# Building x1 and combining the experts on GpSimd instead of VectorE in an LSTM–RNN–experts–LSTM kernel

### What is the reference?

```python
x = x + LSTM(x, h0=cond)          # L0: z = x_t @ Wx + b + h @ Wh; i, f, o = sigmoid; g = tanh; c = f*c + i*g; h = o*tanh(c)
x = x + RNN(x, h0=cond)           # L1: h = tanh(x_t @ Wx + b + h @ Wh)
x = x + experts(x, cond)          # L2: 4 gated experts (2 of them for 2/3 of the tokens) and one shared one:
                                  #     y_e = gelu(x @ w1_e + b1_e) @ w2_e + b2_e; out = sum_e w[b, e] * mask[e, t] * y_e + shared
x = x + LSTM(x, h0=cond)          # L3
return x                          # the gate's w comes from means of x over all tokens: it is known only after L1's last token
```

### Which lines change?

The two additions that make a half block of x1, and the combining of the experts for blocks 1 to 7, move from VectorE's program to GpSimd's. GpSimd first scales h into a new tile h_whole (one instruction of one input), then adds it to x1, then adds the RNN's h: three instructions for each half block in place of two. The combining keeps its instructions; GpSimd runs those of a block one after the other as soon as the experts' y have been loaded, while VectorE had one at the end of each step. VectorE waits before it writes h over a half block that GpSimd has not taken yet, and before it takes x2 into the output. The combining of block 0, between the loops, stays on VectorE.

```diff
+        h_whole = sb("h_whole", [P, HALF_BLOCK * COLS])
...
+            def h_taken(step, slot):
+                if slot % HALF_BLOCK == 0 and BLOCK <= step <= T + HALF_BLOCK:
+                    dve.wait_ge(x1_part, (step - BLOCK) // HALF_BLOCK + 1)
+
             def lstm_step(step, slot, rnn):
+                h_taken(step, slot)
...
-            def start_x1(c, half):
-                of_block, tokens = piece(c, half)
-                dve.wait_ge(h_parts, PARTS * HALVES * tokens.stop)
-                nc.vector.scalar_tensor_tensor(x1[:, tokens].rearrange(flat), h_seq[:, of_block].rearrange(flat),
-                                               1 / H_SCALE, x1[:, tokens].rearrange(flat), ALU.mult,
-                                               ALU.add).then_inc(x1_part, 1)
-            def end_x1(c, half):
-                of_block, tokens = piece(c, half)
-                dve.wait_ge(x1_part, 2 * c + half + 1)
-                dve.wait_ge(rnn_tanh, tokens.stop)
-                nc.vector.tensor_tensor(x1[:, tokens].rearrange(flat), x1[:, tokens].rearrange(flat),
-                                        rnn_h[:, c % 2, of_block].rearrange(flat), ALU.add).then_inc(x1_ready, 1)
...
-                if lstm and slot == HALF_BLOCK:
-                    start_x1(n, 0)
-                if lstm and slot == HALF_BLOCK + RNN_LAG:
-                    end_x1(n, 0)
...
-                if lstm and slot == BLOCK - 1 and not last_block:
-                    start_x1(n, 1)
-                if slot == RNN_LAG and n > 0:
-                    end_x1(n - 1, 1)
...
-            start_x1(BLOCKS - 1, 1)
-            end_x1(BLOCKS - 1, 1)
...
             def take_x3(n, a, b_):
+                if 0 < n:
+                    dve.wait_ge(x2_op, combined_before(n + 1))
...
-                    if 0 <= slot - COMBINE_SLOT < COMBINE_OPS[n + 1]:
-                        combine(dve, n + 1, slot - COMBINE_SLOT)
...
         @block.gpsimd
         def _(pool):
             nc.gpsimd.memset(ones[:], 1.0).then_inc(consts, 1)
+            def start_x1(c, half):
+                of_block, tokens = piece(c, half)
+                pool.wait_ge(h_parts, PARTS * HALVES * tokens.stop)
+                if 2 * c + half > 0:
+                    pool.wait_ge(x1_part, 2 * c + half)
+                nc.gpsimd.tensor_scalar(h_whole[:], h_seq[:, of_block].rearrange(flat), 1 / H_SCALE, None,
+                                        ALU.mult).then_inc(x1_part, 1)
+            def end_x1(c, half):
+                of_block, tokens = piece(c, half)
+                of_x = x1[:, tokens].rearrange(flat)
+                pool.wait_ge(x1_part, 2 * c + half + 1)
+                nc.gpsimd.tensor_tensor(of_x, of_x, h_whole[:], ALU.add).then_inc(x1_added, 1)
+                pool.wait_ge(x1_added, 2 * c + half + 1)
+                pool.wait_ge(rnn_tanh, tokens.stop)
+                nc.gpsimd.tensor_tensor(of_x, of_x, rnn_h[:, c % 2, of_block].rearrange(flat),
+                                        ALU.add).then_inc(x1_ready, 1)
+            def combine(n, i):
...
+                if i % 2 == 0:
+                    pool.wait_ge(y_loaded[e], 16 * stores_before(e, n + 1))
+                if i > 0:
+                    pool.wait_ge(x2_op, done)
+                if e == E:
+                    nc.gpsimd.tensor_tensor(acc, base, y_back[E].rearrange(flat), ALU.add).then_inc(x2_op, 1)
+                elif i % 2 == 0:
+                    nc.gpsimd.tensor_tensor(part[:, a:b_].rearrange(flat), y_back[e][:, a:b_].rearrange(flat),
+                                            wb[:, e, None, :].to_broadcast([P, HALVES * (b_ - a), B]),
+                                            ALU.mult).then_inc(x2_op, 1)
+                else:
+                    nc.gpsimd.tensor_tensor(acc, base, part[:, a:b_].rearrange(flat), ALU.add).then_inc(x2_op, 1)
+
+            for c in range(BLOCKS):
+                for half in range(2):
+                    pool.wait_ge(xT_ready, HALVES * (c + 1))
+                    start_x1(c, half)
+                    end_x1(c, half)
+            pool.wait_ge(x2_first, HALVES)
+            pool.wait_ge(wb_ready, 1)
+            for n in range(1, BLOCKS):
+                if n == 2:
+                    pool.wait_ge(mid_dve, 2)
+                if n > 2:
+                    pool.wait_ge(xz_ready, FILLS * (n - 2))
+                if n > 1:
+                    pool.wait_ge(x3_ready, 2 * (n - 1))
+                for i in range(COMBINE_OPS[n]):
+                    combine(n, i)
```

More of the change, by code:

```diff
@@ L427, in cond_residual_kernel @@
             sem(n) for n in ("rnn_z_ready", "rnn_zs_ready", "rnn_tanh", "rnn_h1_ready", "rnn_h_ready"))
-        x1_part, sum_part = sem("x1_part"), sem("sum_part")
+        x1_part, x1_added, sum_part = sem("x1_part"), sem("x1_added"), sem("sum_part")
         x1_ready, up_done, hid_ready = sem("x1_ready"), sem("up_done"), sem("hid_ready")
@@ L501, in combined_before @@
             return sum(COMBINE_OPS[:n])
[L503 to L524, removed]
         @block.sync
@@ L1775, in _, with piece @@
             nc.gpsimd.memset(ones[:], 1.0).then_inc(consts, 1)
+            def piece(c, half):
+                a = half * HALF_BLOCK
+                return slice(a, a + HALF_BLOCK), slice(c * BLOCK + a, c * BLOCK + a + HALF_BLOCK)
+            flat = "p t h b -> p (t h b)"
+            def start_x1(c, half):
[5 more added lines that the diff above has]
+                                        ALU.mult).then_inc(x1_part, 1)
@@ new lines, in combine @@
+            def combine(n, i):
+                flat = "p t h b -> p (t h) b"
+                done = combined_before(n) + i
+                e = ACTIVE[n][i // 2]
+                a, b_ = served(n, e)
+                assert e < E or i == COMBINE_OPS[n] - 1
+                acc = x2[:, n % 2, a:b_].rearrange(flat)
+                base = x1[:, n * BLOCK + a:n * BLOCK + b_].rearrange(flat) if i < 2 else acc
+                if i % 2 == 0:
[10 more added lines that the diff above has]
+                    nc.gpsimd.tensor_tensor(acc, base, part[:, a:b_].rearrange(flat), ALU.add).then_inc(x2_op, 1)
```

### What did one profiled run look like?

How to read it: one execution, slowest core, us unless ns; L and a number is a source line. 1 busy time by engine, 2 the same in 40 slices (tenths; PEclk the granted TensorE clock), 3 DMA queues, 4 the chain that set the end, 5 groups by cost and what they waited for, 6 DMA issues and landing times.

```text
span 1340.0 us, 57645 instructions
## 1 busy us (share of the span) xinstructions
PE 1246.3 (93%) x22971; PEld 1091.3 (81%) x22971; DVE 1103.1 (82%) x8254; ACT 739.7 (55%) x2910; POOL 0.4 (0%) x5
## 2 busy tenths in 40 slices
PE   9999999999999999999999999999999999976433
PEld 8888888888988898888888888888888888865432
DVE  5888878888888888888978878888887888878775
ACT  4766655656655666655545454555555555453442
POOL 0000000000000000000000000000000000000000
PEclk8999989999999999999999999999999999976555
DMA  5364110010100101010111010100102010010000
GB/s 167 116 211 159 66 66 11 11 51 19 50 11 11 50 19 50 11 43 11 39 44 41 14 62 10 42 26 11 49 11 65 10 45 31 10 57 3 10 2 10
DMA packets 28602, 57.76 MB, mean 43 GB/s; under 512 B 3160, under 2 KB 12972, under 8 KB 27564
## 3 DMA queue, kind: packets, MB, share of 16 engines
q1 hardware_dynamic: 28180, 54.03, 12.1%
q10 hardware_dynamic: 152, 0.04, 0.0%
HBM read 34.67 MB, written 19.40 MB: 40 GB/s over the span
## 4 chain that ended last, share of the span: by engine, by line
PE 75%; DVE 17%; ACT 4%; issue 1%; DVEq 0%; ACTq 0%
PE z_half L648 29%; PE up L648 18%; PE down L648 18%; PE z_rnn L648 7%; PE bulk L648 4%; DVE prod L1324 3%; DVE cell L1330 2%; ACT cell L1027 2%; DVE zs L1318 2%; DVE h L1346 2%; DVE h_seq L1341 2%; DVE o_scaled L1335 2%; DVE h L1342 1%; ACT z_half L1046 1%; DVE rnn_zs L1374 1%
## 5 line engine op out<-in xcount | busy, mean ns | idle before, releaser
L648 PEld LDWEIGHTS z_half<-h,wh 128*128 128x128 f16 x16320 | 450.2, 97 | 182.3 <-DVE h L1346 160.7
L648 PE MATMUL z_half<-h,wh 128*128 128x16 f16 x16320 | 492.0, 170 | 82.6 <-DVE h L1346 80.6
L1027 ACT ACTIVATE cell<-zs 128x32 f32<-128x32 f32 x1020 | 215.4, 229 | 363.0 <-DVE zs L1318 362.3
L648 PE MATMUL up<-x,up_w 128*128 128x256 f32 (+1 forms) x1352 | 319.2, 361 | 0.2 <-ACT hid L1089 0.2
L648 PE MATMUL down<-hid,down_w 128*128 128x256 f32 (+1 forms) x1350 | 316.0, 359 | 0.3 <-ACT y L1079 0.3
L1318 DVE TENSOR_REDUCE zs<-z_half 128x32 f32<-128x64 f32 x1020 | 212.9, 224 | 120.0 <-PE z_half L648 113.7
L1061 ACT ACTIVATE tanh_c<-cell 128x8 f32<-128x8 f32 x1024 | 213.5, 209 | 167.9 <-DVE cell L1330 127.7
L648 PEld LDWEIGHTS up<-x,up_w 128*128 128x128 f32 x1352 | 230.9, 191 | 21.8 <-ACT hid L1089 0.4
L648 PEld LDWEIGHTS down<-hid,down_w 128*128 128x128 f32 x1350 | 228.4, 190 | 21.1 <-issue 0.3
L1324 DVE SCALAR_TENSOR_TENSOR prod<-cell 128x16 f32<-128x16 f32 x1024 | 175.9, 172 | 53.7 <-ACT cell L1027 7.1
L1346 DVE TENSOR_TENSOR h<-h_seq,h 128x8 f16<-128x8 f32 x1024 | 170.6, 167 | 26.7
(11 more groups left out here) (185 smaller groups left out, 691.1 us busy)
## 6 DMA issues: line engine op xcount, KB each, us to landing
expert_out<-y SPq DMA_DIRECT2D x36, 256.0 KB, 2.0
wh<-expert_out SPq DMA_DIRECT2D x28, 256.0 KB, 5.8
x_products<-y SPq DMA_DIRECT2D x12, 512.0 KB, 3.2
xz<-x_products SPq DMA_DIRECT2D x6, 1024.0 KB, 4.9
up_w<-in_L_cond_ew_dram SPq DMA_DIRECT2D x4, 1024.0 KB, 8.0
down_w<-in_L_cond_ew_dram SPq DMA_DIRECT2D x4, 1024.0 KB, 9.7
x_rows<-in_x_dram SPq DMA_DIRECT2D x16, 128.0 KB
wx<-in_L_cond_Wx_dram SPq DMA_DIRECT2D x2, 1024.0 KB, 7.4
```

The costliest lines, as they stand in the source:

```text
L648: return nc.tensor.matmul(out_ap, lhsT, rhs, start=start, stop=stop, skip_group_check=True)
L1027: nc.scalar.activation(cell[:, m, 1:1 + GATES].rearrange("p g b -> p (g b)"), zs[:, m].rearrange("p g b -> p (g b)"), ACT.Tanh, scale=gate ...
```

### How fast was the old version?

| what | value |
|---|---|
| time, median of 3 runs (lowest to highest) | 1340.81 us (1335.68 to 1341.64) |
| profiled execution: own time, span | 1341.84 us, 1340.0 us |
| TensorE matmul busy | 1246.3 us, 93% |
| VectorE (DVE) busy | 1103.1 us, 82% |
| ScalarE (ACT) busy | 739.7 us, 55% |
| GpSimd (POOL) busy | 0.4 us, 5 instructions |
| chain that ended last | TensorE 75%, VectorE 17%, ScalarE 4% |
| TensorE idle before z_half, waiting for VectorE's h | 80.6 us |
| VectorE, two inputs in SBUF, 1024 of each: L1324 prod, L1330 cell, L1341, L1342, L1346 h | 172, 167, 164, 160, 167 ns each |
| VectorE L1318 zs, from PSUM, 1020 | 224 ns each |

### Faster or slower?

New time over old: 1.0446, so slower.

The changed kernel takes 1400.64 us (median of 4 runs, 1395.96 to 1404.08) against 1341.22 us before (median of 4 runs): a ratio of 1.0446, 95% interval 1.0424 to 1.0467, so 59 us slower. The profiled execution took 1400.44 us, its span is 1398.5 us.

A forecast was written before the change was run, and what follows sets the result against it. The two LSTM recurrences' loop through TensorE, VectorE and ScalarE was taken to bound the kernel. To 1339 us it added 50 us (60% of 58 to 116 us of GpSimd), less 2 of gain: 1389 us, 8 in 10 between 1338 and 1430.

The forecast's parts named there:

- The gain: In the LSTM loop: combining and x1 off VectorE free about 0.01 us a step, 1 to 3 us in all.
- The loss: In the LSTM loop: VectorE's instructions with two SBUF inputs wait while GpSimd reads, costing 35 to 70 us, taken as 50.
- GpSimd's time: Moved combining and x1 on GpSimd: 58 us at VectorE's lengths, 116 us at twice those.
- the share: In an LSTM step: VectorE's two-input instructions fill about 1.5 of 2.51 us, so 60% of GpSimd's time is lost.
- The strongest way to the other side: In the LSTM loop: tiny VectorE instructions slip in between, nothing waits for GpSimd, time stays at 1339 us; same: 0.19.

### Why was the prediction right in direction and size, and what it had wrong?

**The main cause.** The change took work off VectorE that cost next to nothing where it was, and put it on an engine whose reading stops VectorE's own. While one of GpSimd's two-input instructions runs (1.28 us for 512 columns), a VectorE instruction with two inputs in SBUF that comes after it waits for its end: beside 86 of GpSimd's 89 such instructions a stretched VectorE instruction ended 0.02 to 0.04 us after GpSimd's, as an h subtraction of 0.17 us that took 1.18 (in 10 of the 86 cases it was o_scaled, of one input). 70 of the 86 belong to the LSTM's step, and TensorE waits for its h at the end (114.5 us in all for 80.6 before): steps of 2.5 us lasted 4.1 and 4.4 us during a combining stretch at an undisturbed clock. Idle GpSimd additions beside the unchanged kernel, read by nobody, cost 51 us by themselves (1390.7 us for 1339.8), where the change itself cost 59. Fills, which read nothing, cost 7.7 us for 117 us of GpSimd (1347.5 us), so the greater part comes with GpSimd's reading.

The Trainium skill's page "SBUF — State Buffer" (Who interferes with whom) says that a VectorE instruction with two SBUF inputs contends with a GpSimd instruction that reads SBUF, and that the second to start blocks fully. The trace agrees for GpSimd's two-input instructions. For its one-input ones it agrees only in part: such an instruction of 1.50 us held VectorE's two-input instructions for its first 0.64 us. The page also says that a one-input VectorE instruction can contend when it runs in a mode with two ports; o_scaled, of one input, was among the stretched ones, up to 1.26 us, but no trace shows which mode it ran in.

**The gain was rightly put near nothing.** The prediction took it to be 1 to 3 us, as a step with a combining instruction lasted 2.52 us and one without 2.51. In the second loop of the kernel before, the 57 steps with such an instruction had a median of 2.49 us and the others, up to the last of them, 2.47. In the changed kernel steps with no GpSimd work beside them still take 2.47 us, and no stretch of 16 steps is faster than before by more than half a microsecond, apart from one where the kernel before had lost clock. The 51 us of VectorE's busy time that were moved (16.4 + 16.4 + 4.8 for the combining, 13.4 for x1) were worth next to nothing.

**The loss had the right mechanism, and a size in which two errors offset each other.** The prediction let VectorE's two-input instructions wait while GpSimd reads, and took 60% of GpSimd's time, put at 58 to 116 us, as lost: 50 us in the middle. The first mis-sized term is GpSimd's time: it was 107 us, as its two-input instructions took 1.75 to 1.9 times as long as VectorE's (734 ns for 421 at 256 columns, 1280 for 688 at 512) and the scaling of h 849 ns. With 107 the same sum gives 64 us. The second is the share: outside the 9.2 us of the falling clock below, the steps lost 51 us, 48% of the 107. That these 51 us stand so close to the 50 is luck. The forecast of 1389 us was 12 us short of the 1400.6 measured, within its range of 1338 to 1430, mostly by the clock, which it did not have, and by the 2 us of gain that it took off.

**The single share of 60% hid two that differ.** The combining instructions of a block follow one another with gaps of about 0.1 us: 47.8 us lost for 70.2 us of GpSimd, 68%. The x1 instructions come one or two at a time: about 0.4 us lost for each 2.3 us of a half block, 18%. Half of their two-input instructions (16 of 32) held an instruction of the RNN, behind which VectorE waits for TensorE in any case (0.20 us in the step at 227.40 us); that this is why the share is smaller was not tested by itself. With the combining left on VectorE and x1 alone on GpSimd the kernel took 1349.1 us, so x1 cost 9 us, about half of it by the fall of the clock below, and the combining some 50.

**A second cost was not foreseen: the granted clock.** Between 600 and 640 us of the changed kernel TensorE's clock lay at 0.66 in the mean, and 16 steps lost 9.2 us, where a half block of x1 elsewhere cost 0.4. The unchanged kernel had 1.00 there, and with idle fills beside it 1.00 as well. With x1 alone moved the clock was 0.83 there, with idle additions beside the unchanged kernel 0.83, and with idle instructions of one input 0.66, though these had cost only about 1 us in the 224 steps before. So, by one profile of each kernel, the fall in this stretch came wherever GpSimd read SBUF in the first loop, and not otherwise. A fall doesn't need GpSimd: the unchanged kernel had 0.86 and 0.89 at 160 to 200 us. What exactly brings it about was not isolated. Smaller falls go with some combining stretches (0.78 from 720 to 740 us, 0.83 from 980 to 1000, where the kernel before had 1.00); what they hold of the 47.8 us was not separated either.

**The strongest way to the other side**, as the prediction put it, was that tiny VectorE instructions slip in between, so that the time stays at 1339 us. It failed: they do slip into the gap of 0.1 us between two GpSimd instructions, one to three at a time, and the next one waits for the end of the following instruction.

### What carries over to other kernels?

Before moving work off a busy engine, look at what ends the wait in the loop it sits in: an instruction that runs inside another engine's time costs next to nothing there (here 0.01 to 0.02 us a step), however many microseconds of busy time it has. GpSimd is no free helper beside a chain of small VectorE instructions with two SBUF inputs; each of its two-input instructions can add up to its full length to the chain, so it has to go where VectorE is idle, reads from PSUM (its sums of z kept their 223 ns), or has slack. An idle copy of the intended work on the other engine, beside the unchanged kernel, tells the price before anything is moved.

### What did the runs show of the hardware?

- How long a GpSimd instruction holds VectorE depends on its form. By the same idle work beside the unchanged kernel: two inputs, held to the end, 51 us lost for 89 us of GpSimd (5.4 of them in the 16 steps with a fall of the clock); one input, two-input instructions held for the first 0.64 of 1.50 us, 28.5 us lost for 124 us (8.7 of them with a fall of the clock); fills, 7.7 us lost for 117 us.
- VectorE's one-input instructions wait where its two-input ones don't. With the idle fills the one-input o_scaled was held 52 times (its mean went from 165 to 179 ns) and the RNN's one-input scaling 31 times, the two-input instructions only in the queue behind an o_scaled; the two-input h subtraction, which does not follow one, kept its 167 ns. Beside GpSimd's one-input instructions o_scaled was held up to their end in 18 cases.
- On GpSimd the one-input scaling of 256 columns took 849 ns, longer than the two-input addition of the same width, 723 ns.
